# Magnitudes and dequantization of seven int5 jobs moved to GpSimd in pieces of 512 columns, with a new merge table

## What was changed

For jobs 1 to 7 the absolute value is taken on GpSimd, as `2*max(w, 0) - w`, in 4 pieces of 512 columns, two operations a piece; job 0 stays on ScalarE. For jobs 0 to 6 the way back from the scale is done on GpSimd in 4 pieces with four operations each (times the reciprocal, two that round and clip in float32, times the scale), in place in the job's own tile; job 7 stays on VectorE. From job 3 on the absolute value is asked for 12 candidates ahead of the job's first candidate, where it was 5; the way back of jobs 0 to 6 stands one candidate later in the program. The three tables of `ORDER` are new lists of numbers (left out here).

```diff
+POOLED = 512
+
+ROUND = 1.5 * 2 ** 23
...
@@ -1500,17 +1510,31 @@
                 b = v_bufs.next()
                 job.v_buf, job.v, self.free = b, b.ap, b.free
                 job.abs_done = q_abs.mark()
+                self.doubled = [q_doubled.mark() for _ in range(0, JOBW, POOLED)] if job.number else None
 
             def act(self, e):
-                at = 0
+                if self.job.number:
+                    return
                 if self.free:
                     e.wait_ge(*self.free)
-                if self.job.half_in:
-                    at = HALF
-                    e.wait_ge(*self.job.half_in)
-                    e.activation(self.job.v[:, 0:at], self.job.w[:, 0:at], ACT.Abs)
+                e.wait_ge(*self.job.half_in)
+                e.activation(self.job.v[:, 0:HALF], self.job.w[:, 0:HALF], ACT.Abs)
                 e.wait_ge(*self.job.arrived)
-                e.activation(self.job.v[:, at:], self.job.w[:, at:], ACT.Abs).then_inc(q_abs.sem, 1)
+                e.activation(self.job.v[:, HALF:], self.job.w[:, HALF:], ACT.Abs).then_inc(q_abs.sem, 1)
+
+            def pool(self, e):
+                if not self.job.number:
+                    return
+                if self.free:
+                    e.wait_ge(*self.free)
+                e.wait_ge(*self.job.arrived)
+                parts = [slice(at, at + POOLED) for at in range(0, JOBW, POOLED)]
+                for part in parts:
+                    e.tensor_scalar(self.job.v[:, part], self.job.w[:, part], 0.0, 2.0, ALU.max, ALU.mult).then_inc(q_doubled.sem, 1)
+                for part, doubled in zip(parts, self.doubled):
+                    e.wait_ge(*doubled)
+                    i = e.tensor_tensor(self.job.v[:, part], self.job.v[:, part], self.job.w[:, part], ALU.subtract)
+                i.then_inc(q_abs.sem, 1)
 
         class Scaled(Step):
 
@@ -1679,12 +1703,39 @@
 
 
             def __init__(self, job):
-                self.job = job
-                b = q_bufs.next()
-                self.q, self.free = b.ap, b.free
-                job.done = b.free = q_done.mark()
+                self.job, self.by_pool = job, job.number < INT5_JOBS - 1
+                n = JOBW // POOLED
+                if self.by_pool:
+                    self.divided, self.lifted, self.rounded = ([t_.mark() for _ in range(n)] for t_ in (q_divided, q_lifted, q_rounded))
+                else:
+                    b = q_bufs.next()
+                    self.q, self.free = b.ap, b.free
+                job.done = q_done.mark()
+                if not self.by_pool:
+                    b.free = job.done
+
+            def pool(self, e):
+                if not self.by_pool:
+                    return
+                job = self.job
+                parts = [(job.w[:, at:at + POOLED], slice(at // GROUP, (at + POOLED) // GROUP)) for at in range(0, JOBW, POOLED)]
+                e.wait_ge(*job.chosen)
+                for w, g in parts:
+                    e.tensor_tensor(by_group(w), by_group(w), bc(job.stat[:, 5, g], 2, GROUP), ALU.mult).then_inc(q_divided.sem, 1)
+                for (w, _), divided in zip(parts, self.divided):
+                    e.wait_ge(*divided)
+                    e.tensor_scalar(w, w, ROUND, ROUND - QMAX, ALU.add, ALU.max).then_inc(q_lifted.sem, 1)
+                for (w, _), lifted in zip(parts, self.lifted):
+                    e.wait_ge(*lifted)
+                    e.tensor_scalar(w, w, ROUND + QMAX, ROUND, ALU.min, ALU.subtract).then_inc(q_rounded.sem, 1)
+                for (w, g), rounded in zip(parts, self.rounded):
+                    e.wait_ge(*rounded)
+                    i = e.tensor_tensor(by_group(w), by_group(w), bc(job.stat[:, 0, g], 2, GROUP), ALU.mult)
+                i.then_inc(q_done.sem, 1)
 
             def dve(self, e):
+                if self.by_pool:
+                    return
                 job, q = self.job, self.q
                 if self.free:
                     e.wait_ge(*self.free)
@@ -1946,13 +1997,13 @@
                     at = s - 16 * j
                     if at == -7:
                         quant.append(Amax(made[j]))
-                    elif at == -5:
+                    elif at == (-12 if j > 2 else -5):
                         quant.append(Magnitudes(made[j]))
                     elif at == -4:
                         quant.append(Scaled(made[j]))
                     elif at == 15 + SUM_AT + 1:
                         quant.append(Choose(made[j]))
-                    elif at == 15 + SUM_AT + 2:
+                    elif at == 15 + SUM_AT + (3 if j < len(todo) - 1 else 2):
                         quant.append(Dequant(made[j]))
                 if s == 10:
                     quant.append(constants)
```

More of the change, by code:

```diff
@@ L275, in build @@
         q_abs = signal("q_abs")
+        q_doubled = signal("q_doubled")
+        q_divided = signal("q_divided")
+        q_lifted = signal("q_lifted")
+        q_rounded = signal("q_rounded")
         q_scaled = signal("q_scaled")
```

## What the kernel has to compute

```python
def mse_quant_dequant(w):                # w: [O, I], groups of 64 along I, QMAX = 15
    wb = w.reshape(O, I // 64, 64)
    amax = jnp.max(jnp.abs(wb), axis=-1, keepdims=True)
    base = jnp.maximum(amax, 1e-08) / QMAX
    best_err, best_scale = inf, base
    for s in np.linspace(0.4, 1.0, 16):
        scale = base * s
        deq = jnp.clip(jnp.round(wb / scale), -QMAX, QMAX) * scale
        err = jnp.sum((deq - wb) ** 2, axis=-1, keepdims=True)
        best_err, best_scale = the smaller error and its scale
    return jnp.clip(jnp.round(wb / best_scale), -QMAX, QMAX) * best_scale
```

## Where the time went without the edit

| | value |
|---|---|
| median of 3 runs | 802.1 us |
| span of the profiled execution (slowest core, core 7) | 797.6 us |
| spans of the 8 cores | 789.7 to 797.6 us |
| TensorE busy | 668.6 us (84%) |
| VectorE busy | 676.2 us (85%) |
| ScalarE busy | 589.6 us (74%) |
| GpSimd busy | 25.7 us (3%) |
| last `Sum` of the five-bit jobs starts | 552.0 us |
| chain that ended last | PE 43%, DVE 37%, ACT 10%, issue 7%, DMA 3% |

### One profiled run, no edit

The page is one execution under the profiler, slowest core; times in us unless marked ns, Lnnn a source line. Parts: engine busy times, 40 slices in busy tenths (PEclk is TensorE's granted clock), DMA queues, the critical chain, the costliest instruction groups (busy, mean ns, idle before and its releaser), DMA issues.

```text
span 797.6 us, 9281 instructions; the slowest of 8 cores (789.7 to 797.6 us)
## 1 busy us (share of the span) xinstructions
PE 668.6 (84%) x3336; PEld 319.0 (40%) x3336; DVE 676.2 (85%) x925; ACT 589.6 (74%) x622; POOL 25.7 (3%) x46
## 2 busy tenths in 40 slices
PE   3997897985776679899999989867797778999897
PEld 1333442431232334354334434333344665654443
DVE  4699999999999999999978989989596998967342
ACT  4999889999889999998999998997544546320110
POOL 3500000000000000000000000000000000000000
PEclk9999999999998999999999999999899959999999
DMA  6952032350130013236435533401998945469220
GB/s 156 324 202 106 1 108 103 125 191 0 62 129 14 0 46 132 74 113 217 143 123 210 175 109 133 158 1 53 223 218 187 224 116 150 119 206 361 72 89 9
DMA packets 29181, 103.34 MB, mean 130 GB/s; under 512 B 3872, under 2 KB 10832, under 8 KB 23760
## 3 DMA queue, kind: packets, MB, share of 16 engines
q1 hardware_dynamic: 19632, 77.58, 30.0%
q10 hardware_dynamic: 4992, 19.92, 7.4%
q0 software_dynamic: 4512, 5.24, 4.3%
HBM read 96.28 MB, written 11.70 MB: 135 GB/s over the span
## 4 chain that ended last, share of the span: by engine, by line
PE 43%; DVE 37%; ACT 10%; issue 7%; DMA 3%; ACTq 0%; DVEq 0%
DVE errs L1649 12%; PE bank L1184 8%; PE half L1605 7%; PE half L1612 6%; ACT w_err L1630 6%; PE bank L1315 5%; PE bank L620 3%; PE bank L1029 3%; ACT w_int L1567 2%; PE half L1184 2%; DMA w_int<-in_n_L_gu 2%; PE bank L943 1%; DVE compact L840 1%; PE half L1602 1%; PE half L554 1%
## 5 line engine op out<-in xcount | busy, mean ns | idle before, releaser
L1649 DVE TENSOR_REDUCE errs<-w_err 128x32 f32<-128x2048 f32 x128 | 287.6, 2280 | 21.7 <-ACT w_err L1630 21.1
L1630 ACT ACTIVATE w_err<-half 128x1024 f32<-128x1024 f32 x256 | 252.7, 1054 | 26.0 <-PE half L1612 18.2
L1567 ACT ACTIVATE w_int<-w_ratio 128x2048 uint8<-128x2048 f32 x120 | 233.6, 1948 | 3.4 <-DVE w_ratio L1525 3.4
L1605 PE MATMUL half<-w_int,w_err 128*128 128x512 fp8e4 x480 | 149.6, 394 | 48.8 <-ACT w_err L1630 48.6
L1612 PE MATMUL half<-w_int,w_err 128*128 128x512 fp8e4 x512 | 157.6, 390 | 2.3 <-DVE w_int L1576 2.3
L1605 PEld LDWEIGHTS half<-w_int,w_err 128*128 128x128 bf16 x480 | 36.5, 99 | 144.7 <-ACT w_err L1630 116.0
L1612 PEld LDWEIGHTS half<-w_int,w_err 128*128 128x128 bf16 x512 | 51.2, 100 | 72.8 <-issue 16.3
L1184 PE MATMUL bank<-slab,xT 128*80 128x352 f32 (+1 forms) x176 | 63.0, 494 | 3.9 <-issue 2.9
L620 PE MATMUL bank<-slab,xT 128*80 128x512 f32 (+4 forms) x128 | 50.5, 523 | 4.6 <-DVE rows L684 3.1
L1029 PE MATMUL bank<-slab,oT 128*80 128x512 f32 x88 | 41.7, 596 | 2.7 <-ACT oT L950 2.7
L1315 PE MATMUL bank<-slab,hidT 128*80 128x512 f32 (+1 forms) x86 | 41.7, 605 | 0.0
(11 more groups left out here) (283 smaller groups left out, 940.5 us busy)
## 6 DMA issues: line engine op xcount, KB each, us to landing
slab<-in_moe_d SPq DMA_DIRECT2D x8, 768.0 KB, 5.6
slab<-in_moe_g SPq DMA_DIRECT2D x8, 704.0 KB, 4.8
slab<-in_moe_u SPq DMA_DIRECT2D x8, 704.0 KB, 4.9
slab<-in_L0a_wq SPq DMA_DIRECT2D x4, 1024.0 KB, 16.6
slab<-in_L0a_wo SPq DMA_DIRECT2D x4, 1024.0 KB, 4.8
slab<-in_L0f_wq SPq DMA_DIRECT2D x4, 1024.0 KB, 4.8
slab<-in_L0f_wo SPq DMA_DIRECT2D x4, 1024.0 KB, 6.1
L_pr_store<-w_nat ACTq DMA_DIRECT2D x4, 1024.0 KB, 3.9
```

What stands on the lines that cost most here:

```text
L1567: e.activation(c.r, c.job.v, ACT.Relu, bias=QMAX, scale=-1.0 / c.n).then_inc(q_placed.sem, 1)
L1605: e.matmul(bank, take, c.before.r[:, part].bitcast(F8), start=False, stop=True, skip_group_check=True)
L1630: e.activation(c.d[:, half * HALF:(half + 1) * HALF], halves[half][:, :], ACT.Square, bias=-c.lacks * c.n).then_inc(q_sq.sem, 1)
L1649: e.tensor_reduce(c.job.errs[:, :, c.k], by_group(c.d), AX, ALU.add).then_inc(q_read.sem, 1)
```

## Measured

Run time went up by 2.7%.

The kernel after takes 826.3 us (median of 6 runs, 820.2 to 844.5), the kernel before 802.0 us. Two of the six fell in a slower state of the chip, with a lower granted clock on one die, so the ratio is that of the other four (820.2 to 831.2 us): 1.027 (1.021 to 1.034), slower by some 22 us, where 12 us less were forecast.

What follows compares the result with a forecast made beforehand. Up to the five-bit jobs' end, ScalarE and VectorE together were taken to bound the kernel, TensorE close behind. ScalarE's 13.9 us less work, trimmed to 12 us for TensorE and waits, gave 790 us from 802.0, range 782 to 799.

Steps and rivals of the forecast that it cites:

- What is taken from both at once shortens the stage: Five-bit stage: ScalarE and VectorE together bound it; 13.9 us off ScalarE, 36.9 off VectorE, 12 us forecast to show.
- GpSimd should stay off the path: Five-bit jobs: GpSimd's added pieces, 15 to 61 us a job against about 66 us a job lasts, delay nothing.
- the slack I had given: Five-bit jobs: both GpSimd tasks were said to have some ten candidates of slack.
- ScalarE keeps its idle time of 50 us: Five-bit stage: ScalarE sets the end with 496.6 us of work; with idle time unchanged, the stage ends 13.9 us earlier.
- the strongest to the other side: GpSimd's 168 pieces each cost VectorE 0.6 us, 44 us in all; about 808 us; slower by over 0.2%: chance 0.10.
- What follows starts earlier by as much: Behind the five-bit stage: last job's way back, layer 1's feed-forward and ternary jobs start earlier by what the stage saves.

## Looking back

### Why the prediction was wrong

**What cost the time.** The main cause is that GpSimd's two-input pieces hold VectorE's short operations. With only those pieces cut from 512 to 64 columns, which leaves out seven eighths of their arithmetic, and the rest as in the change, the kernel took 801.9 us instead of 826.3 (1.002 of the time before instead of 1.027). With pieces of both kinds added to the kernel before, nothing taken away and no table changed, it took 820.5 us (1.026). An 80x80 addition of 0.24 us took 3.72 us, from within the second of four such pieces to the end of the fourth, and 80x4 operations of 0.16 us took 0.97. Of the miss of 34 us (12 us less forecast, 22 more measured) the pieces' length makes 22 (counted under the new table; under the old one it makes 17), the new table and positions 4 to 5, and the rest, 7 to 8, is a gain that was smaller than forecast even with short pieces and the old table. The Trainium skill, SBUF — State Buffer, in its rules on the port pair that VectorE and GpSimd share, says that a VectorE operation with two SBUF inputs and a GpSimd one that reads SBUF exclude each other, the later one standing still for the whole of the other. By that, the trace agrees for the two-input pieces (0.50 to 0.72 us of excess for each VectorE operation with two inputs), and for the sums, which have one input (0.005 us); for one-input pieces, which read SBUF as well, it shows only 0.04 us, and there the measurement decides. VectorE's one-tensor `TENSOR_SCALAR` operations were held by the two-input pieces too, by 0.39 us each.

**"What is taken from both at once shortens the stage": right in kind, less in size.** I took 13.9 us off ScalarE and expected about 12 to show. Up to the last sum ScalarE's work fell by 11.9 us (508.3 to 496.4, medians of the cores); with all pieces cut to 64 columns it fell by 13.6. With the holding gone (pieces of 64 columns) the stage was shorter by 9.8 us under the new table and by 6.6 us under the old one, while VectorE had been relieved of 34 us: ScalarE's idle time did not stay as it was, it grew from 43.8 us to 47.4 and 49.1.

**"GpSimd should stay off the path": right as a wait, wrong as a conclusion.** A piece took 1.06 to 2.11 us, inside the range of 0.63 to 2.5, and a job 38 us, inside 15 to 61. No engine waited for a result of GpSimd on any of the eight cores. For the absolute values the slack I had given, ten candidates or some 40 us, was too wide: on core 2 VectorE took up the absolute values 12 to 26 us after GpSimd had them ready, and once only 2.6 us after. GpSimd reached the path without a semaphore, by making another engine's instructions longer.

**The step that failed: "ScalarE keeps its idle time of 50 us", with holding put at nothing.** The forecast had no term for holding, and took the end of the stage as ScalarE's work plus an idle time that stays. That idle time grew, in the median of the cores, from 43.8 to 69.7 us. I had named this way as the strongest to the other side and gave it 44 us on VectorE, against 36.9 removed, and some 808 us, with one chance in ten. On VectorE it cost about 24 us, not 44, so VectorE's total still fell by 10.7 us, and by my sum that would have been harmless, as ScalarE sets the end. So the direction that I gave one chance in ten came out, but not by the way I had priced: VectorE didn't set the pace again. The sum was of busy times, as if added time could be laid into idle time. It can't here: what is held are not the long sums but the short dependent operations of norm and attention, and TensorE and ScalarE meet their results in a fixed order. On core 2, ScalarE's idle time in the stage rose from 44.4 to 67.0 us and fell back to 47.3 us with the pieces cut to 64 columns; that is 19.7 of the 21.8 us by which the stage got shorter again. Some 24 us of stretching on an engine with slack came out as 22 to 24 us of the stage.

**"What follows starts earlier by as much": wrong, and not looked at.** I took the new table as neutral. Behind the five-bit stage, where GpSimd has no new work, the kernels with the new table needed 248 to 253 us and those with the old one 240 to 243. With the pieces cut to 64 columns, the old table (with its positions) gave 795.2 us and the new one 800.7, or 0.994 and 1.000 of the time that the kernel before took on the same chip as each. So 4 to 5 us of the kernel's time are the table's and its positions': some 9 us more behind the stage, less 3 us in the stage. Table and positions were not tried apart, and which wait in the ternary part makes them was not isolated. The best that any kernel of this study got out of the move, with seven eighths of GpSimd's arithmetic left out, is 0.994 of the time before: 4.5 us, not 12.

### What to carry to other kernels

Moving elementwise work to an idle GpSimd is not free for VectorE: before doing it, list VectorE's short operations that run at the same time (those on two tensors, and `TENSOR_SCALAR` ones), and price each at the length of one to three two-input GpSimd pieces; if they are short links of a serial chain in engines that work in a fixed order, each stretch comes out at the end nearly whole, however much idle time the busy shares show. Prefer one-input forms on GpSimd: here they cost far less of VectorE's time, though some of them took longer themselves. Placing two-input ones beside VectorE's long sums, which were not held, is what the trace suggests; no run here tried it. Ask for a GpSimd result early, as it takes long. A merge table laid anew is a change of its own, to be judged in the stages that the rest does not touch.

### What the runs showed of the hardware that was not expected

- A one-input piece on GpSimd can be dearer than a two-input one. In the change, 128x512 f32 pieces that take a maximum and multiply, or add and take a maximum, or take a minimum and subtract, took 2.0 to 2.1 us, a two-input multiplication 1.06 to 1.11 us and the subtraction 1.33. The Trainium skill, GPSIMD Engine Reference, section 4.1, puts two-input operations at about twice VectorE's time and one-input ones at roughly line rate; the trace agrees for the two-input ones (VectorE's 2.28 us for four times the columns is 0.57 us a piece, an estimate) and doesn't for these one-input forms. In the kernel with work added, a 128x512 piece of minimum and maximum took a median of 0.61 us, so the operation matters, not the number of inputs alone. Source view of that kernel, ns (min/median/max):

```profile
L1519 POOL TENSOR_SCALAR w_ratio<-w_ratio x56: 612/613/1069, 36.1 to 448.4; 128x512 f32<-128x512 f32 x56
...
L1521 POOL TENSOR_TENSOR w_ratio<-w_nat,w_ratio x28: 1260/1275/3319, 41.7 to 454.8; 128x512 f32<-128x512 f32 x28
```

- The second row has a longest of 3319 ns beside a median of 1275: GpSimd's two-input pieces are at times stretched too.
- One VectorE operation of 0.24 us can stand for longer than one piece: it started in the second of four pieces issued one behind the other, and its 3.72 us lasted until the fourth was done, though each is an instruction of its own. At another place each of three operations of 0.16 us stood for one piece only (0.97 us).
